# Causal attention: mask products as quarters of the array, and a shifted fifth row of scores

## The diff under test

The stationary operand of a mask product was the 64x128 half of an identity: the product wrote all 128 partitions of the scores, and two halves were summed. Now it is the 64x64 block of it that isn't zero, and the product writes 64 partitions: the four products of a row lie in the four quarters of the array. And the scores of row 4 (640 keys) begin at column 128 of their banks: its chunks are 384 and 256 columns wide, where they were 512 and 256. VectorE and ScalarE read them from the same `score_bank(i)`.

```diff
         def score_bank(i):
-            return BANK * (i % 2) if i < HALF else 0
+
+            return BANK * (i % 2) if i < HALF else P * (i == HALF)
+
+        def score_chunks(i):
+
+            first, keys = BANK - score_bank(i) % BANK, (i + 1) * P
+            if keys <= first:
+                return ((0, max(2 * P, keys)),)
+            return ((0, first), (first, max(first + 2 * P, keys)))
...
                 keys, at = (i + 1) * P, score_bank(i)
-                for c0 in range(0, keys, BANK):
-
-                    c1 = c0 + max(2 * P, min(keys - c0, BANK))
+                for c0, c1 in score_chunks(i):
                     for m, (part_q, part_k) in enumerate(PARTS):
                         for h in range(2):
                             r = slice(W * h, W * h + W)
                             pe.matmul((ps_qk, ps_s)[h][:, at + c0:at + c1],
                                       qm[r, par, 0, part_q, P * i:P * i + P], qm[r, par, 1, part_k, c0:c1],
-                                      start=(m == 0), stop=(m == len(PARTS) - 1 and keys > c0 + BANK),
+                                      start=(m == 0), stop=(m == len(PARTS) - 1 and keys > c1),
                                       skip_group_check=True)
                 for half in range(2):
                     for h in range(2):
                         r = slice(W * h, W * h + W)
-                        mm = pe.matmul((ps_qk, ps_s)[h][:, at + P * i:at + P * i + P], half_ident[r, half, :],
-                                       cmask[r, half, :], start=False, stop=(half == 1), skip_group_check=True)
+                        a = slice(W * half, W * half + W)
+                        mm = pe.matmul((ps_qk, ps_s)[h][a, at + P * i:at + P * i + P], half_ident[r, half, a],
+                                       cmask[r, half, :], start=False, stop=True, skip_group_check=True)
                         if half:
                             mm.then_inc(S["ca_s"], 1)
```

## The program it belongs to

```python
x = x + 0.5 * ffn_ref(layernorm(x), ...)      # two layers, local attention, window 64
# causal attention
q = einsum('bsd,dhk->bshk', layernorm(x), W_Q)   # k, v likewise
scores = einsum('bqhc,bshc->bhqs', q, k) / sqrt(64)
scores = where(triu(ones((seq, seq)), k=1), -1e6, scores)
probs = softmax(scores)
z = einsum('bhqs,bshc->bqhc', probs, v)
x = x + einsum('bqhc,chd->bqd', z, W_out) + b_out
x = x + 0.5 * ffn_ref(layernorm(x), ...)
```

## Where the time went without the edit

| | |
|---|---|
| median of 3 runs | 2938.36 us |
| the profiled execution | 2940.89 us, span 2939.0 us |
| PE busy | 2567.4 us (87%), 27016 products |
| PEld (weight loads) busy | 2046.1 us (70%) |
| VectorE busy | 1919.5 us (65%) |
| ScalarE busy | 1701.0 us (58%) |
| GpSimd busy | 1176.2 us (40%) |
| score products (L862), each head | 1152, 278 us |
| mask products (L869), each head | 512, 72.3 us, mean 221 or 222 ns |

### Its profile

How to read it: one execution, slowest core, us unless ns; L and a number is a source line. 1 busy time by engine, 2 the same in 40 slices (tenths; PEclk the granted TensorE clock), 3 DMA queues, 4 the chain that set the end, 5 groups by cost and what they waited for, 6 DMA issues and landing times.

```text
span 2939.0 us, 70309 instructions
## 1 busy us (share of the span) xinstructions
PE 2567.4 (87%) x27016; PEld 2046.1 (70%) x27016; DVE 1919.5 (65%) x3364; ACT 1701.0 (58%) x4821; POOL 1176.2 (40%) x732
## 2 busy tenths in 40 slices
PE   4888988888859998999989998999878898888985
PEld 3676767677647776777767776777657677777774
DVE  5777666666456665666656665666667776666663
ACT  3666666666635554555545554555456766676663
POOL 5878767676430000000010000000088876767671
PEclk7999999999979999999999999999979999999998
DMA  4111111111010000000000000000001111111111
GB/s 116 31 33 29 27 32 28 31 27 30 20 41 9 7 4 9 9 8 7 1 13 8 7 4 13 9 7 4 1 21 31 32 28 30 27 30 29 31 29 35
DMA packets 81798, 65.28 MB, mean 22 GB/s; under 512 B 38983, under 2 KB 64371, under 8 KB 81523
## 3 DMA queue, kind: packets, MB, share of 16 engines
q1 hardware_dynamic: 81523, 61.57, 8.6%
HBM read 10.17 MB, written 2.10 MB: 4 GB/s over the span
## 4 chain that ended last, share of the span: by engine, by line
PE 69%; ACT 12%; issue 8%; DVE 7%; DMA 1%; SPq 1%; POOL 0%; DVEq 0%; POOLq 0%; ACTq 0%
PE ps_z L895 8%; PE ps_qk L862 7%; ACT probs L487 6%; PE ps_z L339 5%; PE ps_z L289 4%; PE ps_v L881 4%; PE ps_s L316 4%; PE ps_qk L245 4%; PE ps_t L356 3%; PE ps_v L245 3%; PE ps_w L920 3%; PE ps_t L326 3%; PE ps_w L911 2%; PE ps_w L925 2%; DVE ca_nmax L1216 2%
## 5 line engine op out<-in xcount | busy, mean ns | idle before, releaser
L770 POOL TENSOR_TENSOR rn<-ss,minus_half 128x16 f32<-128x16 f32 x128 | 373.7, 2919 | 149.8 <-DVE ss L659 148.5
L487 ACT ACTIVATE probs<-ps_s,nmax 128x128 f32<-128x128 f32 x1024 | 359.9, 382 | 47.6 <-DVE nmax L670 46.8
L1055 ACT COPY ca_pt<-ps_t 128x128 f32<-128x128 f32 (+3 forms) x384 | 163.2, 425 | 332.1 <-PE ps_t L881 332.1
L764 POOL TENSOR_TENSOR t<-t 128x1024 f32<-128x1024 f32 x128 | 303.6, 2372 | 107.6 <-DVE t L647 107.5
L895 PE MATMUL ps_z<-ca_pt,va 128*64 128x128 f32 x4608 | 307.2, 278 | 0.9 <-DVE ca_z L1194 0.9
L862 PE MATMUL ps_qk<-qm 64*128 64x512 f32 (+2 forms) x1152 | 278.5, 367 | 5.8 <-ACT ca_p L1079 5.8
L862 PE MATMUL ps_s<-qm 64*128 64x512 f32 (+2 forms) x1152 | 278.3, 367 | 0.0
L895 PEld LDWEIGHTS ps_z<-ca_pt,va 128*64 128x64 f32 x4608 | 246.4, 137 | 43.9 <-issue 37.5
L1305 POOL TENSOR_SCALAR xn<-x,ca_mv,ca_rstd 128x128 f32<-128x128 f32 x32 | 24.9, 793 | 620.4 <-PE ps_qk L936 620.3
L602 POOL TENSOR_TENSOR ln_ve<-ln_mv,eps_t 128x4 f32<-128x4 f32 x16 | 3.2, 201 | 638.8 <-DVE ln_mv L595 638.7
L1079 ACT ACTIVATE ca_p<-ps_qk,ca_nmax 128x128 f32<-128x128 f32 (+7 forms) x256 | 189.9, 742 | 117.5 <-DVE ca_nmax L1216 114.9
(11 more groups left out here) (194 smaller groups left out, 6957.5 us busy)
## 6 DMA issues: line engine op xcount, KB each, us to landing
v_mix<-v_cur SPq DMA_DIRECT2D x248, 128.0 KB, 2.3
m_cur<-m_sb SPq DMA_DIRECT2D x32, 256.0 KB, 2.5
h<-y SPq DMA_DIRECT2D x32, 128.0 KB
h<-y SPq DMA_DIRECT2D x32, 127.0 KB
result<-x SPq DMA_DIRECT2D x4, 512.0 KB, 4.2
x<-in_x_in SPq DMA_DIRECT2D x4, 448.0 KB, 7.2
cos_t<-in_rot_cos SPq DMA_DIRECT2D x2, 512.0 KB, 5.7
sin_t<-in_rot_sin SPq DMA_DIRECT2D x2, 512.0 KB, 6.1
```

The source lines that it names most:

```text
L487: e = sc.activation(probs[:, h, :], ps_s[:, P * h:P * h + P], ACT.Exp, bias=nmax[:, v % 2, h:h + 1], accum_out=rsum[:, v % 2, h:h + 1])
L764: g.tensor_tensor(t1[:, s % 2, :, :, :], t1[:, s % 2, :, :, :], t2[:, :, :, :], ALU.add)\
L770: g.tensor_tensor(rn[:, :], ss[:, :], minus_half[:, :], ALU.pow).then_inc(S["powered"], 1)
```

## A guess before measuring

TensorE was taken to bound the causal stage (busy 909 of 970 us). Shape changes of 29 us less 15 for the wave less 5.5 for row 4 gave 8 us lost, taken as 6 after waits: 2944 us, range 2918 to 2955.

## Measured

About level: a run takes 0.34% more time than it did.

The changed kernel took 2950.18 us at the median of 12 runs (2944.56 to 2953.55), beside 2940.43 us for the kernel before (12 runs, 2934.64 to 2943.01). The ratio is 1.0034, with a 95% interval of 1.0025 to 1.0043: 9.8 us slower. The profiled execution took 2945.62 us, its span 2943.7 us; the kernel before had a span of 2939.0 us.

The account below looks back on a forecast made before the run.

Parts of the forecast that it names:

- one wave of masks less: At each row's end in the causal stage, all four quarter masks start together, taking 0.06 us from each row: 15 us.
- The fifth row: Row 4's scores in the causal stage lose 128 columns in three products: 0.17 us saved per pair, 5.5 us over 32.
- The strongest way to the other side: Between scores and masks, only a row-split change needs the wait: gains stand alone, about 2921 us; chance of faster 0.27.
- The reading that carried the prediction: Local stage, full array to quarters: 0.22 us where 0.11 was streaming; the same 0.1 us expected for 64x128 to 64x64.
- 26 us ahead of the masks: Between scores and masks in the causal stage, the new change of tile shape costs 0.1 us in each of 256 rows.
- the way back to scores in the 32 rows 0: Behind the masks of rows 0, scores of the old shape follow, so the shape changes again: 3 us more.
- the 2 us that waits were said to absorb: In the causal stage, waits on VectorE and ScalarE absorb part of the 8 us loss, so 6 was taken.
- within 0.3%: Outcome class for the whole kernel's time, within 0.3% of the kernel before: chance 0.42, beside faster 0.27 and slower 0.31.

## Afterwards

### Why the prediction was right, and where a term was off

**The cause.** The kernel got 9.8 us slower because the mask products now have another tile shape (64x64) than the score products ahead of them (64x128), and TensorE pays about 0.1 us to go from one to the other: the masks start 0.21 us after the last 256-column scores, where products of one shape follow after 0.12 us. Over the 256 rows the time between last scores and masks grew from 40.8 to 63.3 us, in a stage where TensorE was busy 94% of the time before. With one pair of mask products left in each row, the kernel took 13.3 us less than before in the 64x128 shape and 13.6 us more than before as quarters. Number of instructions and streaming are the same, so 27 us (20 to 34 by the intervals; 25.3 by the length of the causal stage in the traces) are the price of the shape.

**Against it stood the gain that was forecast.** The prediction put one wave of masks less at 0.06 us a row, 15 us. In the trace the time between a row's first and last mask product fell from 18.0 to 2.4 us, 15.6 us, and taking one pair of 64x128 mask products out of each row gave 13.3 us. The gain is real, and smaller than the price. The quarters alone made the kernel 13.9 us slower.

**The quarters run side by side, and each costs nothing for itself.** All four start within 0.01 us. Two quarter products instead of four left the kernel as slow (13.6 against 13.9 us above before), and a second wave of two added 17 us to the whole and 13 us to the causal stage, close to its streaming of 0.06 us in 256 rows. So it isn't the number of quarter products or their weight loads; the cost is paid once at each change of shape.

**The fifth row gave what was forecast.** 128 columns less in three products were put at 0.17 us in each of 32 pairs, 5.5 us. The shift alone made the kernel 6.3 us faster (ratio 0.9974, 0.9963 to 0.9984).

**The strongest way to the other side didn't come.** It was that only a change of the row split (how the 128 rows of the array are divided) costs a wait and not one of the column split, with 2921 us. Here the row split stayed at 64 and the column split changed, and the 0.09 us ahead of the masks came. The reading that carried the prediction was from another stage: the step from 128x128 products to 64x64 products in the local stack takes 0.22 us where 0.11 is streaming. There both splits change, so that the price would be the same here was a guess; it held.

**The term that was left out** stands behind the masks. The prediction charged 26 us ahead of the masks, and 3 us for the way back to scores in the 32 rows 0; the step from the masks to the transposes, which was a change of shape before as well, it left as it was. Start to start, the trace has 22.5 us more ahead of the masks, 3.8 us more to following scores, and 5.2 us more to the transposes, 0.02 us in each of 220 rows (0.15 us from the second pair of masks before, 0.18 us from the quarters). So the price is 31.5 us and not 29, less 15.6 for the wave and 4.6 for the shorter row (15 and 5.5 were forecast): 11.3 us where the prediction's terms give 8.5. All the rest of the stage got 2.2 us shorter, about the 2 us that waits were said to absorb; of these, TensorE's idle time before results of VectorE and ScalarE shows 1.4 us (68.3 to 66.9 us), and where the others lie isn't shown. That leaves 9.1 us, where the stage is 9.2 us longer and the time 9.8; 6 were forecast.

**The forecast against the time.** The mechanism and the direction were right, and the size came out at 1.6 times the forecast. 2950.18 us lies inside the range of 2918 to 2955, 6 us above the 2944 that was named; 2 of these come from the base, 2938.36 us by three runs and 2940.43 by twelve. The ratio of 1.0034 is just past the "within 0.3%" that had the largest chance (0.42); its interval of 1.0025 to 1.0043 reaches into both.

The Trainium skill, page "TensorEngine Tiling (Array Packing)", section "Key Properties", says that a change of the tiling mode drains TensorE, while a change of the tile inside a mode does not. These traces agree: 0.12 us between products of one shape, 0.21 us across the change, and no more than 0.01 us between quarters. They put a price on it, which the page doesn't state, of about 0.1 us. That the wait is a drain and not something else at the change of shape no run here tells apart.

### What to carry to other kernels

Before a short product is cut into smaller tiles so that more of them run together, look at the shapes of its neighbours on TensorE: a new shape costs about 0.1 us at each side where there was none, nearly as much as streaming 256 columns (0.12 us). Where another shape followed anyway, the far side cost only 0.02 us more. It pays only for a run of products long enough to win that back, and a mask of 128 columns after scores of another shape is not one. Fewer columns at an unchanged shape, as in the shifted row, come through to the end nearly in full where TensorE sets the pace.

### What the runs showed that was not expected

**A loop that grew a little paid far more than its new instructions.** Making the four quarter products twice added 15 us of work by the timeline and 70 us to the time. TensorE stood still in the row 0 of a head pair, up to 3.0 and then up to 2.3 us, 8 times each, 38.5 us in all. That is twice in each batch, as often as the loop over the head pairs, with its three passes, goes back to its start. The instruction queue moved 254 packets instead of 178. And behind each pair of stalls the granted clock was 0.79 to 0.89 over 15 us, where it had been 1.00 ahead of it; by these clocks the eight stretches lost some 20 us, an estimate that with the 15 and the 38.5 us comes near the 70. The kernels with the same number of instructions as the changed one, or fewer, have no such stall. The Trainium skill, page "Runtime: NRT & Kernel Launch", section "Instruction fetch mechanics", says that a taken branch to code that isn't loaded stops for its fetch. The stalls, with two instruction packets as the only traffic beside them, agree; that the fetch is what TensorE waited for is inferred, as no record names it. At which size of the loop they begin wasn't tried. An experiment that adds instructions to a loop must be read with this in mind, and the same question asked with an equal number of instructions gave 17 us instead of 70.

**Smaller weights were not loaded faster.** With one pair of mask products in each row, a quarter product took 240 ns and its weight load of 64 columns 103 ns, where the 64x128 product took 227 ns and its load 93 ns, though the quarter has half the weights. A second wave of quarters starts 0.08 us behind the first and takes 0.22 us, as the second pair of the kernel before.
